# Where the mean of the second layer norm is taken out: in the attention weights, or in y

## The diff under test

The column-sum matmuls and the subtraction from the weights are left out, so the projections wait for GpSimd's cast alone. ScalarE copies the mean of each chunk from PSUM to `mean2`; VectorE subtracts it from x, two tiles of 128x512 at a time, into `xc` (f32), and multiplies `xc` by rstd, two tiles at a time. Of the four subtractions of chunk 3 two stand before the root and two between the multiplies; all of its multiplies are VectorE's. The ones of the second V buffer are written only after the last y, because `mean2` and `xc` lie in its place. The rate at which each window draws its side work is set to the smaller number of units.

```diff
+    mean2 = at("mean2", [TC], F32, R_V + 12 * KB)
+    xc = at("xc", [2, 2, TC], F32, R_V + 14 * KB)
...
-    def center_units(pieces):
-        do("center", tuple(pieces), side_bank())
-        yield
-        yield
...
-        for m in range(8):
-            put(c, 26 + (3 * m) // 4, "scale", c - 1, m)
+        for i in range(2):
+            put(c, 21 + i, "center", c - 1, i)
+        for i in range(4):
+            put(c, 26 + (3 * i) // 2, "scale", c - 1, i)
+            if i < 2:
+                put(c, 26 + (3 * i) // 2, "center", c - 1, i + 2)
...
-    put(2, 18, "v_ones", 1)
...
-    put(3, 14, "go", lambda: center_units(qk_pieces(0)))
...
-    put(3, 22, "go", lambda: center_units(v_pieces(0)))
...
     do("stat", 2, 3, 5, 3)
+    for i in range(2):
+        do("center", 3, i)
     do("root2")
     go(qk_units(0, 1, 0, "act"))
     go(mid(0, qk_units(0, 0, 1), [(0, 0)]))
-    for m in range(NM):
-        do("scale", 3, m)
+    for i in range(4):
+        do("scale", 3, i)
+        if i < 2:
+            do("center", 3, i + 2)
+    do("v_ones", 1)
...
-                want = (1 if k == 0 else 0 if k < 4 else (k - 3) * 115 / 36)
+                want = (1 if k == 0 else 0 if k < 4 else (k - 3) * 109 / 36)
...
-                want = (k + 1) * (96 + 9 + 2 + (2 if p % 2 == 0 else 0)) / 39.5
+                want = (k + 1) * (96 + 9) / 39.5
...
# tensor
-            elif name == "center":
-                pieces, b = a
-                for n, key in enumerate(pieces):
-                    w.wait_ge(*w_cast.at(key))
-                    bank(b)
-                    for k in range(NM):
-                        i = e.matmul(ps[:, b, 128 * n:128 * n + 128], ones, PIECE[key][1][:, k, :],
-                                     start=(k == 0), stop=(k == NM - 1))
...
-                    w.wait_ge(*centered.at(("qk"[which], p)))
-                    for m in range(NM):
-                        w.wait_ge(*y_made(ch, m))
+                    w.wait_ge(*w_cast.at(("qk"[which], p)))
+                    w.wait_ge(*y_dve.at((ch, 3)))
...
# scalar, mean_square
             e.activation(rstd[:, s, :], ps[:, MEAN_BANK[n, c], :], AF.Square).then_inc(*mean_sq.mark((n, c)))
+            if n == 2:
...
+                w.wait_ge(*x_centered.at((c - 1, 3)))
+                e.activation(mean2[:, :], ps[:, MEAN_BANK[n, c], :], AF.Copy).then_inc(*mean_kept.mark((n, c)))
...
# vector
+                e.tensor_tensor(yb[:, c, 2 * i:2 * i + 2, :], xc[:, i % 2],
+                                rstd[:, 1:2, :].broadcast_to([128, 2, TC]), OP.mult).then_inc(*y_dve.mark((c, i)))
             elif name == "center":
-                    e.tensor_tensor(dst, wst[:, slot],
-                                    ps[:, b:b + 1, 128 * n:128 * n + 128].broadcast_to([128, NM, 128]),
-                                    OP.subtract).then_inc(*centered.mark(key))
...
+                e.tensor_tensor(xc[:, i % 2], x[:, c, 2 * i:2 * i + 2, :],
+                                mean2[:, :].unsqueeze(1).broadcast_to([128, 2, TC]),
+                                OP.subtract).then_inc(*x_centered.mark((c, i)))
...
# gpsimd
-                if c == NCH - 1 and m % 2:
...
-                    e.tensor_tensor(yb[:, c, m, :], x[:, c, m, :], rstd[:, 1, :],
-                                    OP.mult).then_inc(*y_pool.mark((c, m)))
```

More of the change, by code:

```diff
@@ L372, in window @@
             side[10] = bound_units(p + 1)
-            if more:
-                side[11] = center_units(qk_pieces(p + 2))
         if new:
-            side[3] = center_units(v_pieces(gr))
             after[1] = [("cast_v", gr, j) for j in range(2)]
@@ L386, in window @@
             yield
-            yield from center_units(qk_pieces(1))
         if new:
@@ L404, in window @@
             yield from bound_units(p + 1)
-            if more:
-                yield from center_units(qk_pieces(p + 2))
     def window7():
@@ L529, in build_nc @@
         "u1_colsum", "mean_mm", "square_mm", "u1_mm", "v1_mm", "u2_mm", "v2_mm"))
[L530 to L534, removed]
+    qk_mm, v_mm, norm_mm, bound_mm, s_mm, av_mm, o_mm = (signal(n) for n in (
+        "qk_mm", "v_mm", "norm_mm", "bound_mm", "s_mm", "av_mm", "o_mm"))
+    sq_act, mean_sq, mean_kept, root_ln, root, gelu, qm_act, k_act = (signal(n) for n in (
+        "sq_act", "mean_sq", "mean_kept", "root_ln", "root", "gelu", "qm_act", "k_act"))
     bound_ln, bound_root, exped, den_ln, den_inv = (signal(n) for n in (
@@ L541, in build_nc @@
         "xb_dve", "sq_dve", "var_dve", "pb_dve", "qm_dve", "x_add", "y_dve"))
-    centered, qk_dve, nsq_dve, nmax_dve, bound_dve, nbias_dve, v_dve, attn_dve, wo_dve, x_attn = (
-        signal(n) for n in ("centered", "qk_dve", "nsq_dve", "nmax_dve", "bound_dve", "nbias_dve",
+    x_centered, qk_dve, nsq_dve, nmax_dve, bound_dve, nbias_dve, v_dve, attn_dve, wo_dve, x_attn = (
+        signal(n) for n in ("x_centered", "qk_dve", "nsq_dve", "nmax_dve", "bound_dve", "nbias_dve",
                             "v_dve", "attn_dve", "wo_dve", "x_attn"))
-    eps_set, u2_cast, xb_pool, sq_pool, w_cast, ones_set, zeros_set, masked, y_pool = (signal(n) for n in (
-        "eps_set", "u2_cast", "xb_pool", "sq_pool", "w_cast", "ones_set", "zeros_set", "masked", "y_pool"))
+    eps_set, u2_cast, xb_pool, sq_pool, w_cast, ones_set, zeros_set, masked = (signal(n) for n in (
+        "eps_set", "u2_cast", "xb_pool", "sq_pool", "w_cast", "ones_set", "zeros_set", "masked"))
     def xb_made(n, c, i):
@@ L556, in sq_made @@
         return (sq_dve if n == 1 else sq_pool).at((n, c, i))
-    def y_made(c, m):
-        return (y_pool if c == NCH - 1 and m % 2 else y_dve).at((c, m))
     def root_made(n, c):
@@ L710, in tensor @@
                 sums(n, c, b2, tiles(n, c)[1], square_mm)
-                freed[b1], freed[b2] = (mean_sq, (n, c)), (var_dve, (n, c))
+                freed[b1], freed[b2] = (mean_kept if n == 2 else mean_sq, (n, c)), (var_dve, (n, c))
             elif name == "stat_mean":
@@ L733, in tensor @@
                 u1_half(n, c, m, b)
-            elif name == "center":
-                pieces, b = a
-                for n, key in enumerate(pieces):
-                    w.wait_ge(*w_cast.at(key))
-                    bank(b)
-                    for k in range(NM):
-                        i = e.matmul(ps[:, b, 128 * n:128 * n + 128], ones, PIECE[key][1][:, k, :],
-                                     start=(k == 0), stop=(k == NM - 1))
-                i.then_inc(*center_mm.mark(pieces))
-                freed[b] = centered, pieces[-1]
             elif name == "qk":
@@ L774, in tensor @@
                 if u == 0:
-                    w.wait_ge(*centered.at(("v", gr, 1)))
-                    for m in range(NM):
-                        w.wait_ge(*y_made(kt0 // 4, m))
+                    w.wait_ge(*w_cast.at(("v", gr, 1)))
+                    w.wait_ge(*y_dve.at((kt0 // 4, 3)))
                     bank(b)
@@ L814, in tensor @@
                 w.wait_ge(*v_dve.at((gr, 2 * r)))
-                w.wait_ge(*ones_set.at(1))
+                w.wait_ge(*ones_set.at(gr % 2))
                 for j in range(2):
@@ L844, in mean_square @@
             if n == 2:
-                for m in range(NM):
-                    w.wait_ge(*y_made(c - 1, m))
+                w.wait_ge(*y_dve.at((c - 1, 3)))
             else:
@@ L849, in mean_square @@
             e.activation(rstd[:, s, :], ps[:, MEAN_BANK[n, c], :], AF.Square).then_inc(*mean_sq.mark((n, c)))
+            if n == 2:
+                for key in STG[-NST:]:
+                    w.wait_ge(*STG_CAST[key[0]].at(key[1]))
+                w.wait_ge(*x_centered.at((c - 1, 3)))
+                e.activation(mean2[:, :], ps[:, MEAN_BANK[n, c], :], AF.Copy).then_inc(*mean_kept.mark((n, c)))
         def inverse(lo, hi, key):
@@ L954, in scalar @@
                     else:
-                        for m in range(NM):
-                            w.wait_ge(*y_made(NCH - 1, m))
+                        w.wait_ge(*y_dve.at((NCH - 1, 3)))
                     e.activation(LR[q][64 * h:64 * h + 64, :], ps[64 - 64 * h:128 - 64 * h, 4 + q, :],
@@ L1085, in vector @@
             elif name == "scale":
[L1086 to L1091, removed]
-                    e.tensor_tensor(yb[:, c, m, :], x[:, c, m, :], rstd[:, 1, :],
-                                    OP.mult).then_inc(*y_dve.mark((c, m)))
-            elif name == "center":
[L1095 to L1098, removed]
-                    e.tensor_tensor(dst, wst[:, slot],
-                                    ps[:, b:b + 1, 128 * n:128 * n + 128].broadcast_to([128, NM, 128]),
-                                    OP.subtract).then_inc(*centered.mark(key))
+                c, i = a
+                w.wait_ge(*root_made(2, c))
+                w.wait_ge(*mean_mm.at((2, c)))
+                for j in range(4):
+                    w.wait_ge(*sq_made(2, c, j))
+                w.wait_ge(*x_centered.at((c, i)))
```

(22 more changed lines are left out.)

## The computation

```python
def _layernorm(x, axis=-1, eps=1e-5):
    m = jnp.mean(x, axis=axis, keepdims=True)
    v = jnp.var(x, axis=axis, keepdims=True)
    return (x - m) / jnp.sqrt(v + eps)
...
    x = x + 0.5 * _L0_ffn_ref(_layernorm(x, axis=-1), ...)
    x = x + _L0_attn_ref(_layernorm(x, axis=-1), ...)   # q, k, v = y @ Q_w, y @ K_w, y @ V_w
    x = x + 0.5 * _L0_ffn_ref(_layernorm(x, axis=-1), ...)
```

## Baseline

| | us |
|---|---|
| median of 3 runs (lowest, highest) | 921.26 (920.04, 923.81) |
| the profiled execution: its time, its slowest core's span | 920.77, 919.2 |
| TensorE busy | 834.1 (91%) |
| ScalarE busy | 630.5 (69%) |
| VectorE busy | 432.4 (47%) |
| GpSimd busy | 196.7 (21%) |

### Its profile

One profiled execution on the slowest core, in us unless ns is written; L12 is line 12 of the kernel. 1 busy time (PEld: TensorE's weight loads), 2 busy tenths in 40 slices (PEclk: granted clock), 3 DMA queues, 4 the chain that ended last, 5 costly groups with the idle time before them and its releaser, 6 DMA issues.

```text
span 919.2 us, 14059 instructions; the slowest of 8 cores (914.6 to 919.2 us)
## 1 busy us (share of the span) xinstructions
PE 834.1 (91%) x4245; PEld 407.7 (44%) x4328; DVE 432.4 (47%) x643; ACT 630.5 (69%) x792; POOL 196.7 (21%) x207
## 2 busy tenths in 40 slices
PE   4899999887779999999999999989698989999997
PEld 1334444443435546455464554644243434444442
DVE  2247474465456464755547555454434340133222
ACT  2765757542358788888888888899854616766764
POOL 0114051332121222312123121221214130030200
PEclk9999999998899999999999999999899999999999
DMA  8895005210011100201003010010550000021022
GB/s 262 251 330 217 1 2 63 65 28 0 12 46 47 46 1 1 69 36 47 1 2 84 21 47 1 1 71 0 159 162 1 1 24 1 3 90 68 26 92 92
DMA packets 17208, 56.79 MB, mean 62 GB/s; under 512 B 2032, under 2 KB 3312, under 8 KB 16624
## 3 DMA queue, kind: packets, MB, share of 16 engines
q1 hardware_dynamic: 17136, 55.88, 20.1%
HBM read 42.24 MB, written 13.63 MB: 61 GB/s over the span
## 4 chain that ended last, share of the span: by engine, by line
PE 73%; DVE 8%; issue 7%; ACT 6%; DMA 3%; SPq 1%; DVEq 0%; POOL 0%; ACTq 0%; another core or an unknown queue 0%; POOLq 0%
PE ps L802 12%; PE ps L819 11%; PE ps L686 10%; PE ps L751 8%; PE ps L782 6%; PE ps L830 5%; PE ps L670 5%; PE ps L671 4%; PE ps L608 4%; DVE QZ L1119 3%; PE ps L619 2%; DMA stg<-v 2%; ACT pt L943 2%; ACT LR L963 1%; PE ps L760 1%
## 5 line engine op out<-in xcount | busy, mean ns | idle before, releaser
L943 ACT ACTIVATE pt<-ps,small 128x1024 bf16<-128x1024 f32 x320 | 322.7, 1026 | 88.6 <-PE ps L802 80.5
L877 ACT ACTIVATE hb<-ps,cols 128x512 bf16<-128x512 f32 x256 | 173.2, 687 | 82.6 <-PE ps L671 79.8
L819 PE MATMUL ps<-pt,V 128*128 128x512 bf16 (+3 forms) x631 | 171.3, 353 | 8.6 <-DVE attn L1177 7.1
L802 PE MATMUL ps<-QZ,KM 128*128 128x512 bf16 (+3 forms) x620 | 168.7, 352 | 10.7 <-ACT pt L943 6.3
L1275 POOL TENSOR_TENSOR pt<-pt,cb 128x256 bf16<-128x256 bf16 x128 | 86.4, 681 | 387.1 <-ACT pt L943 386.3
L751 PE MATMUL ps<-yb,wqk 128*128 128x512 bf16 x496 | 145.4, 387 | 4.7 <-DVE small L1141 3.7
L819 PEld LDWEIGHTS ps<-pt,V 128*128 128x128 bf16 x640 | 60.3, 99 | 74.5 <-issue 18.3
L802 PEld LDWEIGHTS ps<-QZ,KM 128*128 128x128 bf16 x640 | 61.0, 99 | 67.8 <-issue 21.4
L686 PE MATMUL ps<-hb,u2b 128*128 128x512 bf16 x249 | 74.0, 379 | 2.6 <-ACT hb L877 2.2
L686 PE MATMUL ps<-hb,u2c 128*128 128x512 bf16 x250 | 74.2, 379 | 2.3 <-ACT hb L877 1.6
L782 PE MATMUL ps<-wvb,yb 128*128 128x256 bf16 x512 | 70.9, 272 | 4.0 <-issue 3.5
(11 more groups left out here) (108 smaller groups left out, 875.4 us busy)
## 6 DMA issues: line engine op xcount, KB each, us to landing
x<-x SPq DMA_DIRECT2D x16, 512.0 KB, 12.8
out<-x SPq DMA_DIRECT2D x32, 256.0 KB, 2.1
stg<-u SPq DMA_DIRECT2D x10, 512.0 KB, 12.0
stg<-v SPq DMA_DIRECT2D x10, 512.0 KB, 11.7
wst<-wq SPq DMA_DIRECT2D x8, 512.0 KB, 3.5
wst<-wk SPq DMA_DIRECT2D x8, 512.0 KB, 5.4
wst<-wv SPq DMA_DIRECT2D x8, 512.0 KB, 6.3
wos<-wo SPq DMA_DIRECT2D x8, 512.0 KB, 4.3
```

What stands on the lines that cost most here:

```text
L802: mm = e.matmul(ps[:, 2 * sl + j, lo:TC], KM[s][:, 128 * kt:128 * (kt + 1)], QZ[s][:, h, TC * c + lo:TC * (c + 1)], start=True, stop=True)
L819: mm = e.matmul(ps[:, b, lo:TC], V[gr % 2][:, kt, pr, 64 * h:64 * h + 128], pt[:, i % 4, j, lo:TC], start=(kt == 0), stop=(kt == 4 * c + 3 ...
L877: e.activation(FFN[n][4][:, g % 4, :], ps[:, g % 3, :], AF.Gelu_apprx_tanh, bias=cols[:, C_B1 + fc:C_B1 + fc + 1]).then_inc(*gelu.mark((n, ...
L943: e.activation(pt[:, i % 4, :, lo:TC], ps[:, 2 * (i % 2):2 * (i % 2) + 2, lo:TC], AF.Exp, bias=nbias[:, 2 * (p % 2) + h:2 * (p % 2) + h + ...
```

## Measured

Slower: a run takes 1.1% more time than it did.

The changed kernel took 933.02 us (median of 4 runs, 929.74 to 1010.07), the kernel before 921.52 us beside it (920.04 to 923.81). The ratio is 1.011, 95% interval 1.0081 to 1.0139: slower by 1.1%, where 1.1% faster was forecast.

The account below looks back on a forecast made before the run. TensorE was taken to bound the attention windows where most removed work stood. Savings of 15.5 us (10.8 plus 4.7), less 0.6 and 4.6 us of added work, gave -10.3 us: 911.0 us, from 905 to 917.5.

Parts of the forecast that it names:

- nearly all of 10.8 us, the price of twelve groups of column sums: Attention windows mostly: removing twelve groups of sixteen column-sum matmuls, 0.9 us each, returns nearly all of 10.8 us.
- one wait of 2.36 us: Before the first V product: TensorE's 2.36 us wait for VectorE's subtraction goes; both such waits together give 4.7 us.
- the other wait: Start of the first attention window: TensorE's second 2.36 us wait for VectorE goes; both together give 4.7 us.
- 4.6 was forecast: Chunk 3's scaling on the chain: VectorE's work behind the root rises from 2.7 to 7.3 us, costing 4.6 us more.
- The six wide operations behind the root: Chunk 3: four multiplies and two double-width subtractions on VectorE, priced at 1.218 us each, 7.3 us in all.
- The strongest way to a slower kernel: ScalarE-set windows return only 4.7 us; VectorE's queue costs 4.6, slow-clocked TensorE as much: 926 us; slower by over 0.5%: 0.04.

## Review

### Why the prediction was wrong

**The main cause.** The kernel became slower because the change also reset the rate at which each attention window draws its projections, and that moved the last matmul of the second q projection from step 5 to step 6 of windows 1 to 5. Its eviction by VectorE then stood behind a multiply that waits for ScalarE, and TensorE, which reaches the sum of that projection's squares soon after, waited for squares 17.2 us in the five windows instead of 5.5. With the whole old order put back, and everything else of the change kept, the kernel took 905.63 and 906.17 us, 0.985 of the kernel before instead of 1.011. With the new order put alone into the kernel before, it took 943.3 us, a ratio of 1.028. With the one matmul put back in each of the five windows the changed kernel took 912.62 and 913.11 us, a ratio of 0.993; this gave back 17.6 of the 24.1 us that the order cost in those windows.

**The step that failed.** The prediction said that nearly all of 10.8 us, the price of twelve groups of column sums, would come back, since TensorE bounds the windows and ScalarE has slack there. It read the share of busy time and took the order of the rest as given: no term of its sum stands for the lines of the change that set the drawing rates. TensorE was indeed the busiest engine, but it also waits for a chain of eviction and squares on VectorE, and that chain had no slack to give: in the kernel before TensorE already waited for it ten times in the five windows, 0.7 us at the longest. Seven groups of sums at 0.9 us should have shortened windows 1 to 5 by 6.3 us; they grew by 19.8 us. In the old order they shrank by 4.3 us.

**The terms that held.** The other terms were right in kind and roughly in size. Up to the first projection 5.1 us were saved, where two groups of sums and one wait of 2.36 us make 4.2. Window 0 saved 6.8 us, where three groups and the other wait make 5.1. Both were priced somewhat low: 2.36 us is VectorE's subtraction, while TensorE stood idle for 2.74 and 2.82 us there, and the group at the start of window 0 took 1.46 us on the chain and not 0.9. The transition, in which VectorE now subtracts and multiplies chunk 3 alone, grew by 3.6 us; 4.6 was forecast. The six wide operations behind the root took 7.3 us, as priced. Had the order stayed, the forecast of 911.0 us would have stood 0.5% from the measured time (0.985 of 920.5 is 907).

**The other side that was named.** The strongest way to a slower kernel was said to be that ScalarE sets the windows, and that slow-clocked TensorE work follows the longer queue of VectorE in the transition. ScalarE's busy time in the five windows is 247 us in both kernels, and its wait for TensorE's scores there rose from 25.7 to 42.1 us, so it does not set them. In the transition the granted clock went from 0.93 to 0.90, but the whole stage grew by less than was forecast for the queue alone. The loss was in the windows, for a reason that this rival did not hold.

**The second part of the order.** At the end of each window a chain over VectorE and ScalarE makes the bound, the offset for the exponentials of the next window. The new order drew the last norm matmul in the same step as the bound that needs it, and ScalarE waited 10.8 us in the five windows for that bound instead of 4.4. With the last norm matmul put back as well, the ratio went from 0.993 to 0.989 and the wait to 5.9 us. Some 2 us of the order's cost in these windows stay unexplained.

### What to carry to other kernels

Where a list of steps is shared by engines that each work in order, removing an instruction is two changes: less work, and another interleaving of what stays. Try them apart: first remove the work and keep the places (empty units do it), and only then the places. And before a change of pace, look for a wait that repeats in each window and has no slack left, not at busy shares: here one matmul drawn one step later cost 17.6 us in five windows, more than the some 14 us that the whole change gives with the order kept.

### What the runs showed of the hardware that was not expected

The granted TensorE clock did not follow the wait alone. In the five windows of the changed kernel, on its slowest core, TensorE waited for the squares of the second projection 2.45, 3.63, 2.45, 2.77 and 2.44 us, and the clocks of these windows were 1.00, 0.97, 0.97, 1.00 and 0.97. After the wait in the third the clock of the next 3.43 us was 0.53, close to the lower of its two levels, 1.2 GHz of 2.4; after one of the same 2.45 us in the first window the norm matmul took 0.38 us as at full clock, and the window 59.46 us where those with a drop took 60.73 to 62.51. So the windows in which the clock fell were 1.0 to 3.1 us longer than the two in which it did not, and of the longest 1.2 us is its longer wait. The Trainium skill, page "TensorE: Matmul & The Clock Gate", section "HAM oscillation — how this bites in real kernels", describes a loop in which a wait in each tile puts TensorE back to the lower clock every time. This trace agrees that a wait inside a busy loop can do it, but here it did so in three windows of five on the slowest core, and in three or four on each of the others. In the kernel before with the new order, six cores waited 2.44 to 3.52 us in each of the five windows and kept a clock of 1.00 throughout.
